# Edge loop of a graph-attention kernel: seven accumulations of VectorE interleaved, the eighth added on TensorE and written back by ScalarE

**Profile.** The page is one execution under the profiler, slowest core; times in us unless marked ns, Lnnn a source line. Parts: engine busy times, 40 slices in busy tenths (PEclk is TensorE's granted clock), DMA queues, the critical chain, the costliest instruction groups (busy, mean ns, idle before and its releaser), DMA issues. The chain is left out here.

```text
span 1919.4 us, 47668 instructions
## 1 busy us (share of the span) xinstructions
PE 1699.0 (89%) x10610; PEld 1245.4 (65%) x10610; DVE 1674.4 (87%) x3245; ACT 964.7 (50%) x2351; POOL 1167.1 (61%) x1253
## 2 busy tenths in 40 slices
PE   7968999898999899898998899898825999999997
PEld 5865555555555555555555555565513999999997
DVE  5578999999999999999999999999964788888886
ACT  5554445555555545555455545555431556555554
POOL 3157667776776776776776776776422455555554
PEclk9988999999999999999999999999965999999999
DMA  8727667777777777777777777777573111111110
GB/s 276 234 66 208 186 189 192 194 195 194 192 194 194 195 191 194 194 195 194 192 194 193 194 192 194 193 193 195 142 205 86 35 47 49 43 46 49 45 44 25
DMA packets 145167, 299.07 MB, mean 156 GB/s; under 512 B 39713, under 2 KB 77326, under 8 KB 145133
## 3 DMA queue, kind: packets, MB, share of 16 engines
q0 software_dynamic: 71920, 238.95, 45.3%
q1 hardware_dynamic: 70789, 57.92, 10.2%
q10 hardware_dynamic: 2424, 1.79, 0.3%
HBM read 266.96 MB, written 31.62 MB: 156 GB/s over the span
## 5 line engine op out<-in xcount | busy, mean ns | idle before, releaser
L609 POOL DMA_INDIRECT b_kv<-d_kv,b_idx x880 | 882.2, 1003 | 367.5 <-issue 253.8
L783 PE MATMUL b_o_ps<-b_xw,b_sum_w 128*128 128x264 f32 x1760 | 543.0, 412 | 123.0 <-DVE b_xw L969 61.5
L783 PEld LDWEIGHTS b_o_ps<-b_xw,b_sum_w 128*128 128x128 f32 x1760 | 281.5, 189 | 286.7 <-ACT b_lanes L877 237.3
L877 ACT ACTIVATE b_lanes<-b_o_ps 32x264 f32<-32x264 f32 x880 | 291.4, 376 | 271.6 <-DVE t_acc L980 263.5
L980 DVE TENSOR_TENSOR t_acc<-t_acc,b_o_ps 128x264 f32 x880 | 370.4, 421 | 59.2 <-DVE t_acc L980 26.0
L727 PE MATMUL b_q_ps<-q_parts,b_pick_t 128*128 x2640 | 350.8, 277 | 2.5 <-DVE b_prod L932 2.4
L932 DVE TENSOR_TENSOR b_prod<-b_kv,b_q_ps 128x512 f32<-128x512 f32 x440 | 286.4, 672 | 13.2 <-DMA b_kv<-d_kv,b_idx 9.1
L727 PEld LDWEIGHTS b_q_ps<-q_parts,b_pick_t 128*128 128x128 bf16 x2640 | 243.0, 99 | 68.9 <-issue 4.0
L941 DVE TENSOR_REDUCE b_score<-b_prod 128x32 f32<-128x1024 f32 x220 | 268.4, 1220 | 10.6 <-PE b_turn_ps L770 1.3
L969 DVE TENSOR_TENSOR b_xw<-b_kv,b_prob 128x1056 f32<-128x1056 f32 x220 | 275.0, 1250 | 0.0
L848 ACT ACTIVATE b_pick_t<-b_hot_ps,b_one 128x512 bf16<-128x512 f32 x220 | 151.2, 687 | 109.4 <-PE b_hot_ps L747 106.8
(11 more groups left out here) (217 smaller groups left out, 2164.7 us busy)
## 6 DMA issues: line engine op xcount, KB each, us to landing
b_kv<-d_kv,b_idx POOLq DMA_INDIRECT x880
d_kv<-a_kvst SPq DMA_DIRECT2D x48, 260.0 KB, 4.4
n_t_in<-d_t SPq DMA_DIRECT2D x50, 128.9 KB
n_x_in<-in_x SPq DMA_DIRECT2D x50, 125.0 KB
out<-n_res SPq DMA_DIRECT2D x50, 125.0 KB
d_t<-t_acc SPq DMA_DIRECT2D x1, 5775.0 KB
a_raw<-in_xT SPq DMA_DIRECT2D x9, 640.0 KB, 6.3
b_lanes<-d_nq SPq DMA_DIRECT2D x111, 32.2 KB
```

Of the source, the lines that this page charges most:

```text
L609: nc.gpsimd.indirect_dma_start(out=kv[:, q * BLK + j, :], out_offset=None, in_=dram["kv"], in_offset=bass.IndirectOffsetOnAxis(ap=idx[:, q ...
L783: nc.tensor.matmul(o_ps[j % 4][:, 0:XC], sum_w[:, j * P:(j + 1) * P], xw[:, j, :], start=True, stop=True).then_inc(sum_made, 1)
L877: nc.scalar.activation(lanes[96:P, j, :], o_ps[j % 4][96:P, 0:XC], ACT.Copy).then_inc(cut_copied, 1)
```

**Starting point.**

| | before |
|---|---|
| median of 3 executions | 1922.48 us |
| lowest, highest | 1921.66, 1924.05 us |
| profiled execution, its time | 1921.11 us |
| its span in the profile | 1919.4 us |
| mean granted TensorE clock | 0.968 of full |
| TensorE matmul busy, 400 to 800 us | 361.02 of 400 us |
| VectorE busy, 400 to 800 us | 379.49 of 400 us |
| ScalarE busy, 400 to 800 us | 204.19 of 400 us |
| GpSimd busy, 400 to 800 us | 282.18 of 400 us |

**Computes.**

```python
score = jnp.einsum('ehd,ehd->eh', K[src], Q[dst]) / np.sqrt(HD) + edge_bias
m = jax.ops.segment_max(score, dst, num_segments=n)
ex = jnp.exp(score - m[dst])
denom = jax.ops.segment_sum(ex, dst, num_segments=n)
attn = ex / denom[dst]
out = jax.ops.segment_sum(attn[:, :, None] * V[src], dst, num_segments=n)
```

**Patch.** VectorE's order in a block becomes: weigh 0, multiply, accumulate 0, multiply, accumulate 1, reduce, accumulate 2, weigh 1, accumulate 3, scan, accumulate 4, scan, accumulate 5, multiply, accumulate 6, multiply, reduce; the load of its tile numbers moves to the front. Step 7 has no accumulation on VectorE. Its PSUM sum is left open (`stop=False`), and at the start of the next block TensorE adds the tile of `t_acc` to it by a matmul with the identity; ScalarE copies the total back to `t_acc` and then makes the cut copy of step 7. TensorE and ScalarE load the tile number of step 7 into registers from a table of their own, `late`, that SyncE loads. The next block's accumulation 0 waits for ScalarE's write.

```diff
--- before.py
+++ after.py
@@ -32,6 +32,7 @@
 BLK = 8
 BLOCKS = STEPS // BLK
 HALF = BLK // 2
+BY_PE = 7
 RING = 3
 CT = 7
 TAB = CT * P
@@ -489,7 +490,7 @@
         def sem(name):
             return ctx.enter_context(nc.semaphore(name))
 
-        PE, DVE = mybir.EngineType.PE, mybir.EngineType.DVE
+        PE, DVE, SCALAR = mybir.EngineType.PE, mybir.EngineType.DVE, mybir.EngineType.Activation
         kv = sb("kv", [P, RING * BLK, KVC], f32)
         pick_t = sb("pick_t", [P, RING, BLK * P], bf16)
         sum_w = sb("sum_w", [P, BLK * P], f32)
@@ -517,6 +518,7 @@
         spread = flat[0:BLK, 1100:1100 + L]
         minus = flat[0:L, 1930:1930 + L]
         tiles = sb("tiles", [1, RING, BLK], i32)
+        late = sb("late", [1, RING, BLK - BY_PE], i32)
         score = sb("score", [P, L], f32)
         prob = sb("prob", [P, L], f32)
         one = sb("one", [P, 1], f32)
@@ -536,6 +538,7 @@
         row_in = [sem(f"row_in{n}") for n in range(RING)]
         bias_in = [sem(f"bias_in{n}") for n in range(RING)]
         tiles_in = [sem(f"tiles_in{n}") for n in range(RING)]
+        late_in = [sem(f"late_in{n}") for n in range(RING)]
         nq_in = [sem(f"nq_in{n}") for n in range(RING)]
         mod_in = [sem(f"mod_in{n}") for n in range(RING)]
         gathered = [sem(f"gathered{n}") for n in range(RING)]
@@ -557,6 +560,8 @@
         prob_ready = sem("prob_ready")
         x_ready = sem("x_ready")
         sum_made = sem("sum_made")
+        added = sem("added")
+        act_go = sem("act_go")
         acc_done = sem("acc_done")
         cut_copied = sem("cut_copied")
         cut_stored = [sem(f"cut_stored{n}") for n in range(2)]
@@ -622,6 +627,9 @@
             def load_tiles(b, q):
                 sp.dma_start(tiles[:, q, :], dram["tile"][:, bass.ds(b * BLK, BLK)]).then_inc(tiles_in[q], 16)
 
+            def load_late(b, q):
+                sp.dma_start(late[:, q, :], dram["tile"][:, bass.ds(b * BLK + BY_PE, BLK - BY_PE)]).then_inc(late_in[q], 16)
+
             def load_bias(b, q):
                 sp.dma_start(bias[q], dram["bias_r"][bass.ds(b * BLK, BLK), :]).then_inc(bias_in[q], 16)
 
@@ -648,6 +656,8 @@
                 if not first:
 
                     store_cut(b - 1, 1)
+                    if more2:
+                        load_late(b + 2, (q + 2) % RING)
                 if far:
                     q1 = (q + 1) % RING
 
@@ -684,6 +694,8 @@
             for b in range(3):
                 load_tiles(b, b)
             for b in range(3):
+                load_late(b, b)
+            for b in range(3):
                 load_bias(b, b)
                 load_nq(b, b)
             load_idx(3, 1, 0)
@@ -781,12 +793,21 @@
 
                     pe.wait_ge(cut_copied, BLK * b + j + 1)
                     nc.tensor.matmul(o_ps[j % 4][:, 0:XC], sum_w[:, j * P:(j + 1) * P], xw[:, j, :],
-                                     start=True, stop=True).then_inc(sum_made, 1)
+                                     start=True, stop=j < BY_PE).then_inc(sum_made, 1)
+
+            def add_sums(b, tile, j):
+
+                pe.wait_ge(acc_done, BLK * b + j + 1)
+                nc.tensor.matmul(o_ps[j % 4][:, 0:XC], ident[0:NT, :], t_acc[0:NT, bass.ds(tile[j - BY_PE], 1), :],
+                                 start=False, stop=True).then_inc(added, 1)
 
             def slot(b, turn, q, first, more, more2):
                 q1, q2 = (q + 1) % RING, (q + 2) % RING
                 t1, t2 = (turn + 1 if q >= 2 else turn), (turn + 1 if q >= 1 else turn)
                 n = 4 * b + 6
+                q0, t0 = (q + 2) % RING, (turn - 1 if q == 0 else turn)
+                if not first:
+                    add_sums(b - 1, regs(late[0:1, q0, :], late_in[q0], t0), BLK - 1)
                 if more2:
                     hot_rows(t2, q2, 0, n)
                     ahead = regs(tiles[0:1, q2, :], tiles_in[q2], t2)
@@ -826,6 +847,8 @@
             for pair in range(4):
                 pick_q(1, 1, pair, every[2 * pair:2 * pair + 2])
             slots(pe, slot)
+            q = (BLOCKS - 1) % RING
+            add_sums(BLOCKS - 1, regs(late[0:1, q, :], late_in[q], (BLOCKS - 1) // RING), BLK - 1)
             pe.wait_ge(max_kept, BLOCKS)
             for n in range(2):
                 last = nc.tensor.transpose(turn_ps[0:BLOCKS, n * L:(n + 1) * L], kept[:, n, :], ident[0:L, 0:L])
@@ -876,9 +899,25 @@
                     act.wait_ge(cut_stored[j // HALF], 16 * b + 16)
                 nc.scalar.activation(lanes[96:P, j, :], o_ps[j % 4][96:P, 0:XC], ACT.Copy).then_inc(cut_copied, 1)
 
+            def put_sums(b, j, tile):
+
+                act.wait_ge(added, b + 1)
+                nc.scalar.activation(t_acc[:, bass.ds(tile[j - BY_PE], 1), :], o_ps[j % 4][:, 0:XC].unsqueeze(1),
+                                     ACT.Copy).then_inc(acc_done, 1)
+
+            def regs(q, turn):
+                act.wait_ge(late_in[q], 16 * turn + 16)
+                act.sem_inc(act_go, 1)
+                return nc.values_load_multi_w_load_instructions(
+                    late[0:1, q, :], engines=[SCALAR], min_val=0, max_val=T_TILES - 1,
+                    skip_runtime_bounds_check_because="a count of at most T_TILES - 1 comparisons")[1]
+
             def slot(b, turn, q, first, more, more2):
                 q2 = (q + 2) % RING
                 n = 4 * b + 6
+                if not first:
+                    put_sums(b - 1, BLK - 1, regs((q + 2) % RING, turn - 1 if q == 0 else turn))
+                    copy_cut(b - 1, BLK - 1)
                 if more2:
                     hot_rows(q2, 0, n)
                 copy_cut(b, 0)
@@ -893,7 +932,7 @@
                     keep_max(b + 1)
                     exponential(b + 1)
                     hot_mod(1, n + (3 if more2 else 1))
-                for j in range(4, BLK):
+                for j in range(4, BY_PE):
                     copy_cut(b, j)
 
             for n in range(4):
@@ -903,6 +942,8 @@
             exponential(0)
             keep_max(0)
             slots(act, slot)
+            put_sums(BLOCKS - 1, BLK - 1, regs((BLOCKS - 1) % RING, (BLOCKS - 1) // RING))
+            copy_cut(BLOCKS - 1, BLK - 1)
             act.wait_ge(kept_turned, 1)
             act.wait_ge(x_ready, 2 * BLOCKS + 6)
             nc.scalar.activation(score[0:BLOCKS, :], turn_ps[0:BLOCKS, 0:L], ACT.Copy)
@@ -979,34 +1020,35 @@
                     at = t_acc[:, bass.ds(tile[j], 1), :]
                     V.tensor_tensor(at, at, o_ps[j % 4][:, 0:XC].unsqueeze(1), ALU.add).then_inc(acc_done, 1)
 
+                dve.wait_ge(tiles_in[q], 16 * turn + 16)
+                dve.sem_inc(dve_go, 1)
+                tile = nc.values_load_multi_w_load_instructions(
+                    tiles[0:1, q, 0:BY_PE], engines=[DVE], min_val=0, max_val=T_TILES - 1,
+                    skip_runtime_bounds_check_because="a count of at most T_TILES - 1 comparisons")[1]
                 dve.wait_ge(prob_ready, b + 1)
                 weigh(0)
                 if more:
                     multiply(b + 1, t1, q1, 2)
+                accumulate(0)
+                if more:
                     multiply(b + 1, t1, q1, 3)
-                dve.wait_ge(tiles_in[q], 16 * turn + 16)
-                dve.sem_inc(dve_go, 1)
-                tile = nc.values_load_multi_w_load_instructions(
-                    tiles[0:1, q, :], engines=[DVE], min_val=0, max_val=T_TILES - 1,
-                    skip_runtime_bounds_check_because="a count of at most T_TILES - 1 comparisons")[1]
+                accumulate(1)
                 if more:
                     reduce(b + 1, 1)
-                accumulate(0)
+                accumulate(2)
                 weigh(1)
-                accumulate(1)
-                accumulate(2)
+                accumulate(3)
                 if more:
                     scan_forward(b + 1, t1, q1)
-                accumulate(3)
+                accumulate(4)
                 if more:
                     scan_back(b + 1, q1, True)
+                accumulate(5)
                 if more2:
                     multiply(b + 2, t2, q2, 0)
-                accumulate(4)
+                accumulate(6)
                 if more2:
                     multiply(b + 2, t2, q2, 1)
-                for j in range(5, BLK):
-                    accumulate(j)
                 if more2:
                     reduce(b + 2, 0)
 
```

**Predicted.** It took VectorE to bound the edge loop before, the gain being capped by in-order TensorE; -0.57 + 0.55 + 0.7, less 0.15 of slack, gave +0.53 us a block, +57 us over some 108 blocks: 1979 us, range 1925 to 2018.

**Effect.**

| | before | after |
|---|---|---|
| median of 4 executions | 1923.26 us | 2142.51 us |
| lowest, highest | 1921.66, 1927.42 us | 2138.53, 2144.27 us |
| profiled execution: time, span | 1921.11, 1919.4 us | 2141.68, 2140.0 us |
| mean granted TensorE clock | 0.968 | 0.907 |

The account below looks back on a forecast made before the run.

Parts of the forecast that it names:

- VectorE bounds the loop, and 1.2 us of it is freed a block: Edge loop: VectorE, busy 379.49 of 400 us, sets the block; interleaving seven accumulations and moving the eighth frees about 1.2 us.
- TensorE's wait of 0.57 us for the weighted values is given back, and the added matmul costs 0.55 us instead: TensorE, per block: the idle time for weighted values goes, -0.57 us; the matmul with the identity adds +0.55 us.
- the register load the forecast had left out of its sum: TensorE's new register load: the forecast said it could add to the time, and gave it no size.
- The score's turn waits about 0.7 us longer because the reduction stands behind accumulations 0 and 1: TensorE, per block: the reduction comes about 3.3 us after the first sum starts, the turn came at 2.63; +0.7 us.
- About 0.15 us a block of slack elsewhere: Small slack elsewhere in the block was to take perhaps 0.15 us off the added +0.68 us, leaving +0.53.
- The wait of 0.54 us that the sum of step 7 has for ScalarE's copy: TensorE's 0.54 us idle for a ScalarE copy is not given back: a one-hot matrix must be converted first.
- The forecast's other side: Reduction in time, added matmul inside existing waits: TensorE needs 10.8 us a block, about 1861 us; faster overall had chance 0.22.

**Why the prediction was wrong: the way was right, the size was not.**

The change made the kernel 219 us slower (1923.26 to 2142.51 us); 57 us had been forecast, with an upper bound 124.5 us below the result. The main cause is twofold. The new order of the work on VectorE and ScalarE lengthens the closed chain of waits that sets a block, from 11.37 to 12.64 us on average at full clock, about 136 us; and in 77 of 106 blocks TensorE's clock now falls to half while it picks rows of Q, about 84 us more.

1. **VectorE bounds the loop, and 1.2 us of it is freed a block: the first step to fail.** VectorE was busy for 379.49 of 400 us, but the block was closed by a loop through TensorE and VectorE: from TensorE's first sum of the block to the turn of the scores (their transpose for the scans) 2.63 us, on to the differences (the scores less the segment maxima) 5.06, and then over VectorE's reduction, which overwrites the scores and so waits for the differences, and the weighing back to the first sum 3.68. These add up to 11.37. The reduction starts 0.53 to 0.54 us after the last matmul of the differences begins, in the kernel before and in every other one. Accumulations of VectorE lay outside that loop, so taking waits from them could not shorten it. The two were close: ahead of the reduction VectorE's own sequence left 0.06 to 0.17 us (it starts 0.40 to 0.51 us after the last accumulation in nearly every block, where 0.34 us is the usual distance), and the profile shows no wait there. In a run that kept the added matmul but put the reduction ahead of accumulation 0, the register load behind the multiplications and ScalarE's one-hot rows ahead of its write of the total, with four spare matmuls a block that kept the clock full, VectorE waits 1.02 us for the differences in a block, and the kernel takes 1935.05 us, not less than before (1923.84 us beside it). The Trainium skill, Perfetto Trace Analysis, section Identifying the Most-Contended Engine, has one find the bottleneck engine by occupancy, for VectorE the share of time in which it is busy, and optimize that engine first; here the busiest engine was relieved and nothing was gained, so by this measurement a busy share of 95% is no proof.

2. **TensorE's wait of 0.57 us for the weighted values is given back, and the added matmul costs 0.55 us instead: wrong in both terms.** Their net was put at about nothing. That wait is the end of the loop's last part, and the part did not shrink: it took 3.87 us in two of three blocks at full clock and 4.47 in the third, against 3.68. All of that lies between the reduction and the weighing on VectorE: the weighing starts 1.32 us after the reduction, and about 1.93 us in the third block, where it was 1.13 before. In the third block VectorE has a gap of 0.70 us there in which the profile shows no other engine to wait for. With the register load put back behind the multiplications (and the two other placements undone) the distance was 1.13 us again, which fits the load as its cause, though the load was not moved alone. The added matmul itself took 0.54 us in sequence (1031.57 to 1032.11 us) and is hidden: with the three placements undone and the clock kept full it stayed in every block, and the blocks took 11.44 us in two of three cases. In the third they took 11.70, with a gap of about 0.4 us on TensorE ahead of the first sum that fits the register load the forecast had left out of its sum; no run shows that load alone.

3. **The score's turn waits about 0.7 us longer because the reduction stands behind accumulations 0 and 1: right, and mis-sized by 0.17 us.** It comes 3.50 us after the first sum, against 2.63. With the new order of VectorE alone the distance was 3.49 us and TensorE waited 0.80 us for the reduction. The missing 0.17 us lie at the start of that chain: accumulation 0 begins 0.95 us after the first sum, where 0.71 for the sum and 0.05 for the handover had been put. What had been overlooked is a second wait of the same size beside it: ScalarE writes the total and the cut copy of step 7 ahead of the one-hot rows, so the first pick of Q waits 0.48 us. With only step 7 moved to TensorE and ScalarE, and VectorE's old order, the distance was 3.47 us all the same, and 3.3 us in two blocks at full clock. Undoing one of the two would have brought at most 0.2 us here; both had to go.

4. **About 0.15 us a block of slack elsewhere: not found.** The middle part of the loop is 5.06 us in both kernels. The wait of 0.54 us that the sum of step 7 has for ScalarE's copy stayed, as had been forecast.

5. **Not in the sum at all, and the largest miss: the clock.** All durations were taken at the full clock of the trace of before (1.00 from 400 to 800 us), and a fall was put at nothing. In the changed kernel the granted clock is 0.90 from 400 to 1300 us: it stands at 0.50, the lower of its two levels, while TensorE picks the rows of Q at the end of most blocks, so that twelve matmuls take 2.74 us instead of 1.48 and the block 13.67 us instead of 12.44 or 13.03. In the blocks of 13.67 us that follow another such block TensorE's waits were 0.54 us for ScalarE's copy and 0.36 to 0.51 us for its one-hot rows, and no longer one came before the fall; in the block that opens a series it waited for VectorE instead, twice, for between 0.3 and 0.9 us. With eight matmuls more a block, put where TensorE would wait for ScalarE soon after, the clock stayed at 1.00 from 400 to 1300 us and the time fell from 2142.51 to 2058.83 us. The Trainium skill, TensorE: Matmul & The Clock Gate, section What's actually happening, says that the clock is gated by how busy TensorE has been of late; the trace agrees as far as more work at the same places kept it up (0.90 to 1.00), and its rows show only 0.50 and 1.00 within the loop, apart from windows that hold a change.

The two parts add up: 2058.83 is 136 us above the 1922.3 us that the kernel before took beside it, and 84 us below the changed kernel. The first agrees with the loop: two blocks of 12.44 us and one of 13.03 are 12.64 us on average, and (12.64 - 11.37) us in 107 blocks is 136 us. Term by term, the forecast fell short by 162 us: 84 for the clock, about 44 for the last part of the loop (+0.39 us a block on average where -0.02 had been put), 18 for the score's turn (0.87 against 0.7) and 16 for the slack of 0.15 us that was not there. The way was no luck: the score's turn, the largest term against the change in the forecast, is also the largest at full clock.

The forecast's other side (1861 us, if the reduction came in time and the matmul fell into waits) failed on its first condition; and even with that condition met, with the three placements undone and the clock full, the kernel takes 1935 us, because the loop then has nearly its old length (11.53 us).

What stays open: what makes the clock fall in one block and not in another. Every fall inside the edge loop, in the two blocks of the kernel before, in the changed kernel and in the runs of its parts, began 1.6 to 2.1 us after the sum of step 7 that had waited 0.54 us for ScalarE's copy. But that wait is in every block of the kernel before as well, so it is not enough by itself. The stretch just ahead of the fall, from the turn of the scores on, takes 5.06 us in either kernel. The wait for ScalarE's one-hot rows is new, but with the three placements undone it was gone and 20 of 107 blocks still had the fall; four matmuls ahead of the sum of step 6, which cut the wait of step 7 to 0.21 us, ended it there. Not tried either: a second buffer for the scores, so that the reduction need not wait for the differences.

**What to carry to other kernels.**

Before pricing what an instruction reorder frees on the busiest engine, close the loop: follow one iteration from a mark back to the same mark through the waits of all engines, and see whether the freed instructions stand on it; adjacent instructions that wait for each other may sit where the time is free. When work moves ahead of something that another engine needs early (here a reduction, and a conversion of one-hot rows), price the delay of that, not the work. And where TensorE has short waits in every iteration, the granted clock is a term of the forecast: a change that shifts or lengthens them can halve the clock of a stretch, and a few matmuls without use in the waits are a cheap trial of it.

**What the runs showed of the hardware.**

- In the changed kernel the granted clock fell to 0.50 in blocks whose longest wait on TensorE was 0.54 us; the kernel before has waits of 0.54 and 0.57 us in every block and stayed at 1.00 but for two blocks of 106.
- Matmuls without a purpose made a kernel faster: 860 more in all took 84 us off (2142.51 to 2058.83 us), and 440 more took 31 us off (1966.3 to 1935.05 us) in the kernel with three placements undone (reduction, register load and one-hot rows back where they were).
- In the changed kernel the fall repeats block after block once it is there: series of over ten blocks in a row at 13.67 us, and then a few at 12.44 and 13.03. With the new order of VectorE alone it came in one block of six (19 of 107).
